# Attention: each quarter of relation parts sent ahead of the store and the guard rows, with its chain moved up in the engines' orders

## The chip, the cores and the metric

One core of a Trainium2 chip runs the whole program in one launch. The metric is the device time of the execution in microseconds. The parts of the core that matter here: PE (TensorE, matrix products), DVE (VectorE), ACT (ScalarE), POOL (GpSimd), and SP, which issues every DMA (copy between memories) of the stage that the change touches. Each engine runs its own list of instructions in the order in which the code was written; an instruction may wait for a semaphore, and everything behind it on that engine then waits too.

## The reference

The input is 2048 tokens of 128 numbers. First comes one global attention with 16 heads of size 8, then six layers of local attention and feed-forward. The change touches the global attention only:

```python
q = (x @ Wq.T + bq).reshape(b, s, h, hd)      # k and v likewise; x after a layernorm
attn_scores = jnp.einsum('bihd,bjhd->bhij', q, k) / scale
li = x @ rel_W[:, :d].T
lj = x @ rel_W[:, d:].T
logits = li[:, :, None, :] + lj[:, None, :, :] + rel_b
relation_probs = jax.nn.softmax(logits, axis=-1)          # 3 relations for each pair (i, j)
bias = jnp.einsum('bijk,hk->bhij', relation_probs, logical_bias)
gate = jax.nn.sigmoid(x @ gate_W.T + gate_b)
attn_scores = attn_scores + gate * bias
attn_weights = jax.nn.softmax(attn_scores, axis=-1)
out = jnp.einsum('bhij,bjhd->bihd', attn_weights, v)
```

## The kernel before

**Blocks, units, steps.** The 2048 queries are worked off in 16 blocks of 128. A block has two units, one for each half of the heads. A unit has 16 steps, one for each block of 128 keys. So the stage has 512 steps; the code writes them as 8 bodies of 64 steps, which are 4 units (`ul` 0 to 3) or 8 windows (`k`) of 8 steps (`o` 0 to 7). In each step PE computes scores for two tiles. Tile A (24 steps ahead, `LEAD`) serves only to find the largest score: DVE folds it into `colmax` (line 810, or 806 in the first step of a unit). Tile B is the scores proper: ACT takes the exponential (line 659) and PE multiplies it with the values in the step behind (line 570). A tile's scores come from queries and keys (line 528) and from relation parts (line 536).

**Guard rows.** When tile A has been through a unit, PE transposes `colmax` at steps 8 and 10 of the unit before (line 585), DVE makes the negated maxima in three bf16 parts (lines 851 to 861), PE transposes them (the event "guard" at step 13, line 588), DVE copies them to `guardT` (line 867) one step later, and SP writes them with two small DMAs into three rows of the queries `qst` (`guards`, line 993). The B tile of the next unit's first step cannot start without them: in `body` of PE,

```python
if jb == 0:
    pe.wait_ge(guard_dma, (it * 4 + ul + 1) * 16 * 2)
wait_slot(it, held["b", st])
queries_keys(tile_b, par, half, jb, GUARD_ROW + 3)
```

**Relation parts.** A block needs a tile `pst` of relation probabilities, made a quarter of 512 keys at a time. Quarter `n` is opened in one window and closed in the next. Its chain: ACT `clamp` (668), DVE `largest` (815), POOL `pair_args` (508), ACT `pair_exp` (680, 681) and `third` (675), POOL `total` (736, 739), DVE `recip` in four parts of 128 columns (823), POOL `scaled` (744), ACT `first_part` (688), POOL `low_part` (750). Then SP writes it out (`quarter_out`, line 971, one DMA of 512 KB to `p_parts`), waits until that has landed, and reads it back in another layout (`quarter_in`, line 984, eight DMAs of 128 KB to `pst`). The function `moved` issues both. PE waits for a quarter of the next block at steps 8 and 12 of a block's first unit and at steps 0 and 4 of its second (`wait_a`, quarters 0 to 3).

**What sets the order.** Nothing but the written order: in each `body` the window's offset `o` says behind which step an engine does its part of the chain, `unit_events` says at which step PE makes a transposition and DVE reads it a step later, and in SP's `body` the calls follow one another: `queries`, `store` (the finished block, line 1024), `moved`, `guards`, `moved`. SP stands still at the first of them whose semaphore is not there.

The trace writes one line for several equal instructions in a row (x8); a matmul in float32 shows as two.

Of the kernel before, what the change touches and what calls it, by code (L numbers as in the profile page):

```python
# [388 lines left out]
def attention(nc, io, keep):  # L389


    with ExitStack() as ctx:
# [17 lines left out]
        guard = sb("guard", [P, 2, 3, HH // 2], F32)  # L410
# [49 lines left out]
        EARLY = 7  # L460

        def unit_events(ul, first, last):

            ev = {}
            if not (first and ul == 0):
                ev[2] = "out"
                if ul % 2 == 0:
                    ev[4], ev[6] = "heads", "proj"
            if not (last and ul == 3):
                ev[8], ev[10], ev[13] = "max0", "max1", "guard"  # L470
            return ev

        def events_before(it, ul, step, first, last):
# [178 lines left out]
        @block.scalar  # L652
        def _(act):
            def exp_tile(b, st, first):
                act.wait_ge(b_done, b + 1)
                if not (first and st < 2):

                    act.wait_ge(pv_done, b - 1)
                act.activation(prob[:, st % 2, :], psS[:, slot_of("b", st)].rearrange("p a b -> p (a b)"), ACT.Exp)\  # L659
                   .then_inc(e_done, 1)  # L660

            def clamp(n, q, r, par):

                act.wait_ge(own_done, n // 4 + 1)
                if not (isinstance(n, int) and n < 2):
                    act.wait_ge(x_first, n - 1) if early(n - 2) else act.wait_ge(x_done, n - 1 - FIRST)
                    act.wait_ge(e2_done, n - 1)
                act.activation(top[:, r], f[:, 1, quarter(q)], ACT.Relu, bias=own[:, par, 1:2]).then_inc(u_done, 1)

            def third(n, r):  # L670

                act.wait_ge(top_done, n + 1)
                if not (isinstance(n, int) and n < 2):
                    act.wait_ge(pm_done, n - 1)
                act.activation(rec[:, r], top[:, r], ACT.Exp, scale=-1.0).then_inc(e2_done, 1)

            def pair_exp(n, r, par):

                act.wait_ge(x_first, n + 1) if early(n) else act.wait_ge(x_done, n + 1 - FIRST)
                act.activation(rel[:, r, 0], rel[:, r, 0], ACT.Exp, bias=own[:, par, 0:1])  # L680
                act.activation(rel[:, r, 1], rel[:, r, 1], ACT.Exp, bias=own[:, par, 1:2]).then_inc(re_done, 1)

            def first_part(n, r):

                act.wait_ge(pm_done, n + 1)
                if not (isinstance(n, int) and n < 2):
                    act.wait_ge(p_dma[r], n // 2 * (16 * PO))
                act.activation(stage[:, r, :, 0, :], rel[:, r], ACT.Copy).then_inc(hi_done, 1)

            def body(it, first=False, last=False):  # L690
                for st in range(4 * NB):
                    k, o, n, q, r, opens, closes = windows(it, st, last)
                    par = (k + EARLY) // 4 % 2
                    exp_tile(it * (4 * NB) + st, st, first)
                    if opens and o == 0:
                        clamp(n, q, r, par)
                    if opens and o == 2:
                        third(n, r)
                    if opens and o == 3:
                        pair_exp(n, r, par)  # L700
                    if closes and o == 5:
                        first_part(n - 1, 1 - r)

            for n in range(EARLY):
                clamp(n, n % 4, n % 2, n // 4)
                third(n, n % 2)
                pair_exp(n, n % 2, n // 4)
                if n >= 1:
                    first_part(n - 1, (n - 1) % 2)
            body(0, first=True)  # L710
            for it in range(1, 7):
                body(it)
            body(7, last=True)

        @block.gpsimd
        def _(pool):
# [8 lines left out]
            def pair_args(n, q, r):  # L725

                pool.wait_ge(top_done, n + 1)
                pool.wait_ge(hi_done, n - 1)
                pool.wait_ge(lo_done, n - 1)
                args_of(pool, n, q, r).then_inc(x_done, 1)  # L730
# [28 lines left out]
            def body(it, first=False, last=False):  # L759
                for k in range(8):  # L760
                    _, _, n, q, r, opens, closes = windows(it, 8 * k, last)
                    par = (k + EARLY) // 4 % 2
                    if opens:
                        pair_args(n, q, r)
                    if k % 4 == 0 and not (first and k == 0) and not (last and k == 4):

                        blk = it * 2 + k // 4
                        pool.wait_ge(b_done, blk * (2 * NB))
                        take_waits(pool, pool_waits)
                        diagonal(blk + 1, (k // 4 + 1) % 2)  # L770
                    if closes:
                        scaled(n - 1, 1 - r)
                    if opens:
                        total(n, r)
                    if closes:
                        low_part(n - 1, 1 - r)
                    if k % 4 == 0 and not last:

                        copy_own(it * 2 + 2 + k // 4, k // 4 % 2)
# [21 lines left out]
        def _(dve):  # L801
# [97 lines left out]
            def body(it, first=False, last=False):  # L899
                for st in range(4 * NB):  # L900
                    ul, jb = divmod(st, NB)
                    b = it * (4 * NB) + st
                    if jb == 1 and not (first and ul == 0):

                        dve.wait_ge(pv_done, b - 1)
                        dve.tensor_copy(outT[:].rearrange("p a b -> p (a b)"), psO[:, 0:2 * P]).then_inc(o_read, 1)
                    if not (last and st + LEAD >= 4 * NB):
                        al, ja = divmod(st + LEAD, NB)
                        a_max(b + LEAD, st, al, ja)
                    if jb > 0:  # L910
                        take(unit_events(ul, first, last), jb - 1, it, ul, first, last)
                    k, o, n, q, r, opens, closes = windows(it, st, last)
                    if opens and o == 1:
                        largest(n, q, r, (k + EARLY) // 4 % 2)
                    if closes and o in (0, 2, 3):
                        recip(n - 1, 1 - r, {0: 1, 2: 2, 3: 3}[o])
                    if opens and o == 7:
                        recip(n, r, 0)


            dve.memset(psO[:], 0.0).then_inc(zero_o, 1)
            for n in range(EARLY + 1):
                if n < EARLY:
                    largest(n, n % 4, n % 2, n // 4)
                if n < FIRST:
                    first_args(n)
                for part in range(4):
                    if 1 <= n and (n < EARLY or part == 0):
                        recip(n - 1, (n - 1) % 2, part)
                    a = 4 * (n - 2) + part  # L930
                    if 0 <= a < LEAD:
                        ul, ja = divmod(a, NB)
                        a_max(a, a - LEAD, ul, ja)
                        if a == 18:
                            read_m("max0", 0, -1, [0])
                        if a == 20:
                            read_m("max1", 1, -1, [0])
                        if a == 23:
                            read_m("guard", 2, -1, [5])
                if n < FIRST:  # L940
                    first_total(n)
# [6 lines left out]
            n = 20 * 7 + 20 - 3  # L948
# [6 lines left out]
        def _(sp):  # L955
# [47 lines left out]
            def body(it, first=False, last=False):  # L1003
                for ul in range(4):
                    blk = it * 2 + ul // 2
                    if ul % 2 == 0 and not (first and ul == 0) and not (last and ul == 2):

                        sp.wait_ge(b_done, blk * (2 * NB))
                        take_waits(sp, sp_waits)
                        queries(blk + 1, (ul // 2 + 1) % 2)  # L1010
                    if ul % 2 == 0 and not (first and ul == 0):
                        store(blk - 1, events_before(it, ul, 6, first, last) + 1)
                    moved(it, 2 * ul, last)
                    if not (last and ul == 3):
                        guards(events_before(it, ul, 13, first, last) + 1, (ul + 1) % 4)
                    moved(it, 2 * ul + 1, last)

            def store(blk, read):

# [765 lines left out]
```

## Time and profile before

| what | us |
|---|---|
| median of 3 runs (lowest to highest) | 3788.91 (3785.52 to 3793.87) |
| the profiled execution: its time | 3794.89 |
| the profiled execution: its span, first to last instruction | 3793.1 |
| global attention, from its first guard rows to its end | about 245 to 1560 of the span |
| PE busy over the span | 3143.8 (83%) |
| DVE, POOL, ACT busy over the span | 2479.8, 2292.4, 2071.4 |
| mean granted clock of TensorE | 0.936 |

Busy times are sums over a span whose stages have different limits, so the stage that the change touches has to be read by itself: first its busy times by window, then what PE waits for in it, then single instructions in order of time. A granted clock of 1.00 is 2.4 GHz, 0.50 is 1.2 GHz.

### The profile page before, as it was taken

The page shows a single profiled execution, that of the slowest core. Times are in us where ns is not written, and L with a number is a line of the kernel's source. Part 1 is how long each engine was busy: PE and PEld are TensorE (multiplying, and loading weights), DVE is VectorE, ACT ScalarE, POOL GpSimd, SP SyncE. Part 2 cuts the span into 40 slices and gives each one's busy share as a digit, 9 for nine tenths or more (in the row PEclk, how much of TensorE's full clock was granted, in tenths as well). Part 3 has the DMA queues.
Part 4 walks back from the last instruction along what each step waited for, and adds up shares of the span by engine and source line. Part 5 has one row for each costly group of instructions (what it writes and reads, how often), then busy time and mean ns, then how long its engine had stood idle before and what let it go on. Part 6 is the DMA issues. An engine that isn't in the chain of part 4 may idle for free. (4 is left out here: it accounts for less than half of the span.)

```text
span 3793.1 us, 121537 instructions
## 1 busy us (share of the span) xinstructions
PE 3143.8 (83%) x52983; PEld 2305.8 (61%) x52983; DVE 2479.8 (65%) x3404; ACT 2071.4 (55%) x2481; POOL 2292.4 (60%) x1606
## 2 busy tenths in 40 slices
PE   3169899899899998858888888888888888888885
PEld 2146677677677776636666666666666666666664
DVE  5456667677667776346676666766766766667664
ACT  2125555555555554426666666666666666666663
POOL 1334444444444543057777787777777777777773
PEclk7579999999999999979999999999999999999997
DMA  4344444445444444042222222322232222222221
GB/s 106 56 68 78 78 77 80 77 78 84 74 79 83 73 86 75 10 134 60 54 53 75 73 54 61 85 57 58 52 92 56 53 72 75 53 62 52 54 61 37
DMA packets 277483, 260.21 MB, mean 69 GB/s; under 512 B 106264, under 2 KB 220841, under 8 KB 276825
## 3 DMA queue, kind: packets, MB, share of 16 engines
q1 hardware_dynamic: 276232, 252.24, 31.3%
q8 instruction: 418, 6.85, 0.8%
q14 instruction: 113, 0.92, 0.1%
q10 hardware_dynamic: 720, 0.20, 0.0%
HBM read 98.30 MB, written 40.37 MB: 37 GB/s over the span
## 5 line engine op out<-in xcount | busy, mean ns | idle before, releaser
L659 ACT ACTIVATE prob<-psS 128x1024 f32<-128x1024 f32 x512 | 524.6, 1025 | 666.2 <-PE psS L536 664.5
L810 DVE TENSOR_TENSOR colmax<-psS,colmax 128x1024 f32<-128x1024 f32 x480 | 584.2, 1217 | 447.4 <-PE psS L536 447.2
L536 PE MATMUL psS<-diag,pst 128*128 128x64 bf16 x16384 | 596.2, 196 | 9.3 <-issue 9.3
L528 PE MATMUL psS<-qst,kst 48*128 48x128 bf16 (+1 forms) x8192 | 382.4, 224 | 257.6 <-DMA pst<-p_parts 187.1
L536 PEld LDWEIGHTS psS<-diag,pst 128*128 128x128 f16 x16384 | 530.3, 100 | 72.5 <-issue 21.2
L1263 PE MATMUL R<-wqkv,xsT 128*128 128x512 f32 x1152 | 557.5, 607 | 1.5 <-ACT qT L1399 1.1
L528 PEld LDWEIGHTS psS<-qst,kst 48*128 48x128 bf16 (+1 forms) x8192 | 241.6, 97 | 408.3 <-issue 157.3
L1527 POOL TENSOR_TENSOR pr<-pr,rnq 128x1024 f32<-128x1024 f32 x96 | 182.8, 1905 | 392.9 <-DVE pr L1608 392.9
L508 POOL TENSOR_TENSOR rel<-f,top 128x1024 f32<-128x1024 f32 x61 | 144.5, 2368 | 428.5 <-DVE top L815 428.0
L570 PE MATMUL psO<-prob,v 128*9 128x128 f32 x8192 | 329.3, 278 | 12.4 <-issue 11.8
L744 POOL TENSOR_TENSOR rel<-rel,rec 128x1024 f32<-128x1024 f32 x64 | 151.0, 2360 | 259.3 <-DVE rec L823 259.3
L1263 PEld LDWEIGHTS R<-wqkv,xsT 128*128 128x128 f32 x1152 | 199.0, 192 | 164.4 <-issue 162.8
L1484 POOL TENSOR_TENSOR rnq<-ssq,half 128x16 f32<-128x16 f32 x96 | 281.8, 2935 | 8.0
L1484 POOL TENSOR_TENSOR rnk<-ssq,half 128x16 f32<-128x16 f32 x96 | 281.4, 2931 | 8.0
L1330 PE MATMUL R<-w,xnT 128*128 128x341 f32 x384 | 176.6, 594 | 100.6 <-DVE xnT L1592 100.6
L1497 POOL TENSOR_TENSOR t<-t 128x1024 f32<-128x1024 f32 x96 | 227.2, 2367 | 35.2 <-DVE t L1548 35.2
L823 DVE RECIPROCAL rec<-tot 128x128 f32<-128x128 f32 x256 | 241.0, 942 | 4.0 <-POOL tot L739 4.0
L1554 DVE TENSOR_REDUCE ssq<-sq 128x16 f32<-128x1024 f32 x192 | 233.2, 1215 | 10.8 <-ACT sq L1417 3.7
L1545 DVE TENSOR_TENSOR t<-R,tab 128x1024 f32<-128x1024 f32 x192 | 228.4, 1190 | 18.0 <-PE R L1263 9.1
L1601 DVE TENSOR_TENSOR gs<-hs 128x341 f32<-128x341 f32 x96 | 49.6, 516 | 285.3 <-ACT hs L1448 285.3
L1434 ACT ACTIVATE kT<-R 64x1024 f32<-64x1024 f32 x192 | 195.5, 1018 | 69.2 <-PE R L1314 68.0
L1518 POOL TENSOR_TENSOR t<-t 128x1024 f32<-128x1024 f32 x96 | 225.7, 2351 | 10.6 <-DVE t L1548 10.6
(190 smaller groups left out, 6274.5 us busy)
## 6 DMA issues: line engine op xcount, KB each, us to landing
v<-vs SPq DMA_DIRECT2D x576, 128.0 KB, 2.4
pst<-p_parts SPq DMA_DIRECT2D x512, 128.0 KB, 5.0
p_parts<-stage SPq DMA_DIRECT2D x64, 512.0 KB, 3.1
v<-vs SPq DMA_DIRECT2D x384, 64.0 KB, 2.0
wqkv<-in_L_ffn_Wqkv SPq DMA_DIRECT2D x18, 512.0 KB
q_stack<-qpart SPq DMA_DIRECT2D x6, 512.0 KB
qst<-q_stack SPq DMA_DIRECT2D x32, 96.0 KB, 6.0
wo<-in_L_ffn_Wo SPq DMA_DIRECT2D x6, 512.0 KB
```

The lines of the kernel that those rows point to most:

```text
L528: pe.matmul(dst[:, hp, P * p:P * (p + 1)], kst[r, pair, P * jb:P * (jb + 1)], qst[r, par, pair, :], start=(p == 0), stop=False, skip_group ...
L536: last = pe.matmul(o, pst[:, par, g, P * jb:P * (jb + 1)], diag[:, par, g, h0:h0 + HH // 2, :], start=False, stop=(g == NG - 1), skip_grou ...
L570: last = pe.matmul(psO[32 * c:32 * c + HD + 1, P * s:P * (s + 1)], v9[:, jb, HH * half + hl, :], prob[:, jb % 2, col:col + P], start=(jb = ...
L659: act.activation(prob[:, st % 2, :], psS[:, slot_of("b", st)].rearrange("p a b -> p (a b)"), ACT.Exp)\
L810: dve.tensor_tensor(dst, src, dst, ALU.max).then_inc(a_read, 1)
L823: dve.reciprocal(rec[:, r, cols], tot[:, r, cols]).then_inc(rr_done, 1)
L1263: last = pe.matmul(R[bank][:, c, :], xsT[:, par, :], w[:, INNER * which + 512 * c:INNER * which + 512 * (c + 1)], start=True, stop=True)
L1484: pool.tensor_tensor(dst, ssq[:, i, :], half1[:, 0:LH], ALU.pow).then_inc(m["rn_done"], 1)
L1497: pool.tensor_tensor(t1[:, 1, :], t1[:, 1, :], t2[:, 1, :], ALU.add).then_inc(m["add_done"], 1)
L1518: pool.tensor_tensor(t1[:, 0, :], t1[:, 0, :], t2[:, 0, :], ALU.add).then_inc(m["q_added"], 1)
L1545: dve.tensor_tensor(o1, q, tb(2 * i, 0, LD), ALU.mult)
L1554: dve.tensor_reduce(ssq[:, i, :], sq[:].rearrange("p (h d) -> p h d", d=LD), AX.X, ALU.add)\
```

## The change

Nothing is added to the work and nothing taken away. On SP each `moved` now stands ahead of `store` and of `guards`. The chain of a quarter is pulled forward: three of the four `recip` parts go into the opening window (behind its steps 5, 6, 7), the fourth to step 0 of the closing one; POOL begins a window with `scaled`, and `low_part` comes ahead of `total` and of the block's `diagonal`; `first_part` goes from step 5 to step 2. The guard's transposition goes from step 13 to step 12.

```diff
@@ unit_events
-                ev[8], ev[10], ev[13] = "max0", "max1", "guard"
+                ev[8], ev[10], ev[12] = "max0", "max1", "guard"
@@ ACT, body
+                    if closes and o == 2:
+                        first_part(n - 1, 1 - r)
                     if opens and o == 2:
                         third(n, r)
                     if opens and o == 3:
                         pair_exp(n, r, par)
-                    if closes and o == 5:
-                        first_part(n - 1, 1 - r)
@@ POOL, body
+                    if closes:
+                        scaled(n - 1, 1 - r)
                     if opens:
                         pair_args(n, q, r)
+                    if closes:
+                        low_part(n - 1, 1 - r)
+                    if opens:
+                        total(n, r)
                     if k % 4 == 0 and not (first and k == 0) and not (last and k == 4):
...
                         diagonal(blk + 1, (k // 4 + 1) % 2)
-                    if closes:
-                        scaled(n - 1, 1 - r)
-                    if opens:
-                        total(n, r)
-                    if closes:
-                        low_part(n - 1, 1 - r)
@@ DVE, body
-                    if closes and o in (0, 2, 3):
-                        recip(n - 1, 1 - r, {0: 1, 2: 2, 3: 3}[o])
-                    if opens and o == 7:
-                        recip(n, r, 0)
+                    if closes and o == 0:
+                        recip(n - 1, 1 - r, 3)
+                    if opens and o >= 5:
+                        recip(n, r, o - 5)
@@ DVE, before the first body
-                    if 1 <= n and (n < EARLY or part == 0):
+                    if 1 <= n and (n < EARLY or part < 3):
@@ SP, body
+                    moved(it, 2 * ul, last)
                     if ul % 2 == 0 and not (first and ul == 0):
                         store(blk - 1, events_before(it, ul, 6, first, last) + 1)
-                    moved(it, 2 * ul, last)
+                    moved(it, 2 * ul + 1, last)
                     if not (last and ul == 3):
-                        guards(events_before(it, ul, 13, first, last) + 1, (ul + 1) % 4)
-                    moved(it, 2 * ul + 1, last)
+                        guards(events_before(it, ul, 12, first, last) + 1, (ul + 1) % 4)
```

SP, the first unit of a block in the middle of the stage (`x<-x_sb` is the store of a finished block, `p_parts` and `pst` a quarter's way out and back, `guardT` the guard rows), before:

```order
L961 DMA qst<-q_stack 48x8x128 x2
L1024 DMA x<-x_sb 128x128
L971 DMA p_parts<-stage 128x4x512
L984 DMA pst<-p_parts 16x8x512 x8
L993 DMA qst<-guardT 3x4x128 x2
L971 DMA p_parts<-stage 128x4x512
L984 DMA pst<-p_parts 16x8x512 x8
```

The same place now:

```order
L961 DMA qst<-q_stack 48x8x128 x2
L971 DMA p_parts<-stage 128x4x512
L984 DMA pst<-p_parts 16x8x512 x8
L1024 DMA x<-x_sb 128x128
L971 DMA p_parts<-stage 128x4x512
L984 DMA pst<-p_parts 16x8x512 x8
L993 DMA qst<-guardT 3x4x128 x2
```

The two guard DMAs (line 993) stood ahead of a unit's second quarter; now they stand behind its write (971), behind SP's wait for that write, and behind its eight reads (984).

POOL, one window without a new block (`rel`, `rec`, `tot` belong to a quarter's chain, `stage` holds what is sent), before:

```order
L508 TENSOR_TENSOR rel<-f,top 128x1024
L744 TENSOR_TENSOR rel<-rel,rec 128x1024
L736 TENSOR_TENSOR tot<-rel 128x512
L739 TENSOR_TENSOR tot<-tot,rec 128x512
L750 TENSOR_TENSOR stage<-rel,stage 128x2x512
```

The same window now:

```order
L744 TENSOR_TENSOR rel<-rel,rec 128x1024
L508 TENSOR_TENSOR rel<-f,top 128x1024
L750 TENSOR_TENSOR stage<-rel,stage 128x2x512
L736 TENSOR_TENSOR tot<-rel 128x512
L739 TENSOR_TENSOR tot<-tot,rec 128x512
```

The last link of the chain (750) moved from the end of the window to its middle, behind the next quarter's `pair_args` (508).

DVE, steps 11 to 15 of a unit, from the last instruction that makes the guard (861) over the folds of tile A (810) and the copy of the guard rows (867), before:

```order
L861 CAST guard<-gpart 128x3x2x4
L823 RECIPROCAL rec<-tot 128x128
L810 TENSOR_TENSOR colmax<-psS,colmax 128x1024 x3
L867 CAST guardT<-psM 24x128
L810 TENSOR_TENSOR colmax<-psS,colmax 128x1024
L823 RECIPROCAL rec<-tot 128x128
```

The same steps now:

```order
L861 CAST guard<-gpart 128x3x2x4
L810 TENSOR_TENSOR colmax<-psS,colmax 128x1024 x2
L867 CAST guardT<-psM 24x128
L823 RECIPROCAL rec<-tot 128x128
L810 TENSOR_TENSOR colmax<-psS,colmax 128x1024
L823 RECIPROCAL rec<-tot 128x128
```

The reciprocal behind the guard's making is gone from step 11, the guard rows are copied one fold earlier, and two reciprocals of the next quarter follow at steps 13 and 14.

## Rows read from the trace of the kernel before

**Rows 1.** Busy time by window (PE, weight load, DVE, ACT, POOL; clock; DMA), the attention stage.

```profile
245.00:1560.00 1315.00, 1188.93 (x31413) 928.17 (x31413) 915.87 (x1162) 685.65 (x772) 588.94 (x315) 0.97 0.43 76
```

**Rows 2.** What PE waits for in that stage: us in total, times, longest.

```profile
PE psS L528 <- DMA pst<-p_parts: 50.5, 15, 4.8
PE psS L528 <- DVE colmax L810: 33.2, 33, 1.5
PE psS L528 <- DMA qst<-guardT: 11.9, 24, 0.6
```

**Rows 3.** Timeline of PE, 883 to 910: start, us, what, [idle before it <- releaser].

```profile
883.22 0.40 PE L528 MATMUL psS<-qst,kst 48*128 48x128 bf16 x8
885.06 0.40 PE L528 MATMUL psS<-qst,kst 51*128 51x128 bf16 x8 [1.45 <-DVE colmax L810]
...
892.55 0.40 PE L528 MATMUL psS<-qst,kst 51*128 51x128 bf16 x8 [0.52 <-DMA qst<-guardT]
...
894.48 0.76 PE L528 MATMUL psS<-qst,kst 48*128 48x128 bf16 x16
...
897.46 1.11 PE L536 MATMUL psS<-diag,pst 128*128 128x64 bf16 x32
...
905.16 1.04 PE L528 MATMUL psS<-qst,kst 48*128 48x128 bf16 x16 [3.51 <-DMA pst<-p_parts]
...
909.32 1.11 PE L536 MATMUL psS<-diag,pst 128*128 128x64 bf16 x32
```

**Rows 4.** Timeline of SP, same stretch (start, us that issuing took).

```profile
889.87 1.55 SPq L993 DMA_DIRECT2D qst<-guardT  x2
891.60 0.39 SPq L971 DMA_DIRECT2D p_parts<-stage  x1
894.81 3.70 SPq L984 DMA_DIRECT2D pst<-p_parts  x8
```

**Rows 5.** Timeline of DVE, same unit from its step 8 on.

```profile
872.25 1.23 DVE L806 COPY colmax<-psS 128x1024 f32<-128x1024 f32 x1
...
876.72 0.74 DVE L815 SCALAR_TENSOR_TENSOR top<-f,own,top 128x512 f32<-128x512 f32 x1
...
882.98 0.94 DVE L823 RECIPROCAL rec<-tot 128x128 f32<-128x128 f32 x1
883.84 1.16 DVE L810 TENSOR_TENSOR colmax<-psS,colmax 128x1024 f32<-128x1024 f32 x1
```

**Rows 6.** Timeline of POOL, same window.

```profile
877.54 2.37 POOL L508 TENSOR_TENSOR rel<-f,top 128x1024 f32<-128x1024 f32 x1 [7.66 <-DVE top L815]
884.01 2.36 POOL L744 TENSOR_TENSOR rel<-rel,rec 128x1024 f32<-128x1024 f32 x1 [4.09 <-DVE rec L823]
...
888.92 2.14 POOL L750 TENSOR_TENSOR stage<-rel,stage 128x1024 f16<-128x1024 f32 x1
```

**Rows 7.** Timeline of ACT, same window.

```profile
877.74 1.02 ACT L659 ACTIVATE prob<-psS 128x1024 f32<-128x1024 f32 x1 [1.27 <-PE psS L536]
...
880.48 1.02 ACT L659 ACTIVATE prob<-psS 128x1024 f32<-128x1024 f32 x1 [1.19 <-PE psS L536]
...
887.46 1.05 ACT L688 ACTIVATE stage<-rel 128x1024 f16<-128x1024 f32 x1
```

**Rows 8.** Timeline of SP at the start of the stage, ahead of the first body.

```profile
231.35 5.21 SPq L984 DMA_DIRECT2D pst<-p_parts  x8
236.61 1.60 SPq L993 DMA_DIRECT2D qst<-guardT  x2
```

**Rows 9.** Timeline of PE, the first B tile behind those guard rows.

```profile
242.02 0.61 PE L528 MATMUL psS<-qst,kst 51*128 51x128 bf16 x8 [11.01 <-DMA qst<-guardT]
```

**Rows 10.** Timeline of PE behind the longest wait for relation parts.

```profile
732.44 1.04 PE L528 MATMUL psS<-qst,kst 48*128 48x128 bf16 x16 [4.84 <-DMA pst<-p_parts]
...
737.17 1.41 PE L536 MATMUL psS<-diag,pst 128*128 128x64 bf16 x32
```

**Rows 11.** Busy time by window behind the wait that ended at 905.16; clock, DMA share and GB/s last.

```profile
905.00:909.00 4.00, 3.84 (x73) 3.19 (x75) 1.23 (x1) 0.95 (x1) 3.03 (x3) 0.57 0.02 4
```

## The prediction

> **What bounds the kernel now.** I read the busy times of the attention stage first, then PE's waits in it, then one unit instruction by instruction. In the stage PE is busy 1189 of 1315 us at a granted clock of 0.97, every other engine at most 916 [rows 1]. PE sets the pace, so a change here is worth what it takes from or adds to PE's waits. Three are in its reach [rows 2]: 50.5 us for relation parts (15 waits, one for nearly each block: the fourth quarter, which comes last), 33.2 us for DVE's fold of tile A, and 11.9 us for the guard rows, about half a microsecond a unit. So even with all of it gone the change could not save more than 95.6 us and what the clock loses behind these waits.
>
> The unit that I follow has its step 8 at 872.25 on DVE [rows 5]. Its second quarter is a fourth one. There SP issues the guard rows at 889.87, then the quarter's write at 891.60, and 3.21 us later, once that has landed, the eight reads at 894.81 [rows 4]. The guard rows let PE go at 892.55, 2.68 us after their issue began. The quarter lets it go at 905.16, 10.35 us after the first of its reads was issued, and PE had then waited 3.51 us [rows 3].
>
> **The earlier quarter: what it saves.** In the changed kernel three reciprocals are done before the window, the fourth follows the tile of step 8 (872.25 + 1.23 + 0.94 = 874.4), and `scaled` takes 2.36 [rows 6], so it is done by 876.8, ahead of `largest`, which stands where it stood (876.72 to 877.46) [rows 5]. `pair_args` then runs as it does now, 877.54 to 879.91 [rows 6]. `first_part` follows the exponential that ends at 878.76, and takes 1.05: done at 879.81, with 0.67 left for `third` before the next exponential at 880.48 [rows 7]. So `low_part` can run from 879.91, takes 2.14 and ends at 882.05, where it now ends at 891.06 [rows 6]: 9.0 us earlier. I add 0.2 until SP issues the write (in [rows 4, 6] it is 0.54, but behind the guard rows) and 3.21 until it has landed: the reads start at 885.46, not 894.81. PE's need for that quarter stood 3.51 us before its landing, so 9.35 us ends the wait. All 15 go: -50.5 us.
>
> Behind such a wait PE is also slow: in the 4 us from 905 the granted clock is 0.57, near the lower level of 1.2 GHz [rows 11]. From the first matmul behind the wait to the relation parts of the following step it is 4.16 us (905.16 to 909.32); the same distance without a wait is 2.98 (894.48 to 897.46) [rows 3]. That costs 1.2 us. Behind the longest wait it is 4.73, which costs 1.75 [rows 10]. I take 1.5: 15 x 1.5 = -22.5 us.
>
> **The guard rows: what they cost.** They now stand in SP's list behind the eight reads. SP is free 3.7 us after the first read's issue [rows 4], at 889.2, and by then their data is there, since it is copied a step earlier than now. So they are issued about when they were, 889.2 against 889.87. The question is when they land. The trace has this very sequence once, ahead of the first body: eight reads from 231.35, guard rows from 236.61 [rows 8], and PE waits 11.01 us and goes on at 242.02 [rows 9]. That is 5.41 us after the guard's issue, not 2.68, and 10.67 us after the first read, close to the 10.35 after which a quarter's own last bytes were there. The small DMAs land with the reads in front of them. So in each unit PE's B tile goes on at 885.46 + 10.35 = 895.81 and not at 892.55: 3.26 us later. This difference holds already what the unit gains on the way, since the landing is set by step 8 and not by PE's arrival: without the reciprocal of step 11 DVE's next fold comes 0.86 earlier (883.84 back to 882.98) [rows 5], and of the 1.45 us of PE's wait at 885.06 [rows 3] about 0.6 stays, in which the guard's transposition, a step earlier now, finds room. PE then stands at 892.03 - 0.86 = 891.17, ready, and waits 4.6 us. A separate gain from the 33.2 us of rows 2 is thus not in the sum.
>
> How many units: 7 bodies with 4 units and one unit of the last body have a second quarter in front of their guard rows, 29. 29 x 3.26 = +94.5 us. And a wait of 4.6 us lies between the 3.51 and the 4.84 behind which the clock fell [rows 3, 10]: 29 x 1.5 = +43.5 us.
>
> The Trainium skill has the rule for this in "DMA: Bandwidth & Descriptors", section "Queues, rings and completion order": SP's DMAs share one ring on each DMA engine, and an engine takes the descriptors of a ring in order, so a small copy does not overtake the large ones ahead of it. It speaks against this order, and [rows 8, 9] agree with it. By the rule alone the sum would keep its sign.
>
> **Edits that I cost at nothing.** The reciprocals keep their number, and DVE is idle 399 us of the stage [rows 1]; at step 13 one now meets the guard's copy, which may hold up a fold by some tenths, but the wait for the guard rows that follows swallows it. The two more ahead of the first body lie under the 11.01 us there [rows 9]. `diagonal` comes later in its window behind POOL's other work; POOL is busy 589 of 1315 us [rows 1], and nothing needs it before step 8. If it were late by a step (2.6 us, 1315 over 512 steps), PE would lose that in each of 15 blocks, +39 us. `total` also comes later, and the first `recip`, with the folds of tile A behind it on DVE, waits for it; its two additions handle as many numbers as `pair_args`, so from 882.05 they end near 884.5, and the first `recip` now stands behind the fold of step 13, behind the B tile that starts at 885.06 [rows 3], 0.86 earlier with the change. So I take 0; without that cover a microsecond would be lost in each of 59 windows. The store goes behind a quarter; only the next block's result waits for it.
>
> **The sum.** -50.5 - 22.5 + 94.5 + 43.5 = +65 us. The profiled execution took 3794.9, so 3859.9. It is 6.0 above the median of the runs, which takes the forecast for the median to 3854 us.
>
> The bounds: the landing may come 9.4 to 11 us after the reads rather than 10.35, and the write's landing may take 3.1 to 4 us; together -1.1 to +1.5 us a unit, -32 to +44 us. The clock's price between 1.2 and 1.75 moves the sum by 14 waits more than now, -4 to +4 us.
>
> **Rivals.** *The guard rows overtake the reads* (the other side). Then they land 2.68 us after their issue, as at 889.87 to 892.55 [rows 3, 4]: 889.2 + 2.7 = 891.9, 0.65 us earlier than now, with a wait of 0.7 us and no fall of the clock. The sum is -50.5 - 22.5 - 29 x 0.65 = -92 us, 3697 us. For it speaks that SP issues them no later than today; against it the one place where the sequence occurs [rows 8, 9], where no other instruction stands between the guard's issue and PE's going on. It decides at (50.5 + 22.5) / 29 = 2.5 us: if each unit loses less than that behind its guard rows, the clock counted in, the kernel is faster. [...] Chance 0.11.
>
> *The guard wait comes but the clock stays up*, or the wait is so short that it hardly falls: -50.5 - 22.5 + 94.5 = +21.5, 3810 us. Against it speaks that both waits of this size shown here were followed by a slow step. Chance 0.09.
>
> *The chain moves up less than it says*, because one of its links now waits at its new place (`low_part` for `first_part`, or `first_part` for `scaled`, with exponentials behind it on ACT). Each microsecond that the write leaves later makes every guard row later by as much: at 2 us, 29 x 2 = +58 on top, 3912 us. The rows leave 0.1 us between `first_part` and `pair_args`, so it takes a slip elsewhere. Chance 0.08.
>
> **How the numbers follow.** The likeliest case, guard rows landing with the reads, has 0.72, with 3854 us and a range of its own from 3822 to 3890. The three rivals take the rest. The range that should hold the time in 8 of 10 is 3795 to 3892: it takes in the case without the clock's fall and leaves out the overtaking guard rows and the late chain. A measurement of this kernel tells 0.2%, 7.6 us, from no change. Faster than that is the first rival and a little of cases between, 0.13; within it 0.04; slower 0.83.
>
> **What would show it.** PE's waits for relation parts in the stage fall from 50.5 us to near nothing, whatever else happens. The wait for guard rows rises from 11.9 us to about 130, in some 29 waits of 4 to 5 us, each with a few microseconds of clock near 0.5 behind it, so that the stage's mean clock falls. SP issues a quarter's write about 10 us after the fold of step 8, and the guard rows right behind the eighth read. If instead the guard waits stay below 1 us, the step on the landing is wrong and the kernel is faster. If the waits for relation parts stay, the chain did not move.

## The result and the profile after

The changed kernel takes 3855.4 us (median of 4 runs, 3854.1 to 3859.3) where the kernel before took 3791.4 beside it (4 runs). The ratio is 1.0168, with a 95% interval from 1.0153 to 1.0183: slower by 1.7%.

PE's waits in the attention stage, as in [rows 2] (engine, line, waited for: us in total, times, longest), now read:

```profile
PE psS L528 <- DMA qst<-guardT: 126.0, 29, 5.4
PE psS L528 <- DVE colmax L810: 15.4, 38, 0.4
PE psS L536 <- issue: 11.8, 12, 2.0
PE psO L570 <- issue: 3.5, 6, 1.0
PE psS L528 <- issue: 3.1, 5, 1.3
```

The row for relation parts is gone, and the guard rows, a tenth as large before, are now the first: 29 waits of 4.3 us each. Below are two windows, as in [rows 11] and [rows 1] (the clock is the third number from the end): the first 4 us after one of the guard waits, then the stage up to 65 us later than in [rows 1]:

```profile
926.00:930.00 4.00, 3.69 (x68) 2.96 (x70) 2.31 (x3) 1.46 (x2) 0.14 (x1) 0.59 0.02 4
245.00:1625.00 1380.00, 1219.59 (x31548) 950.05 (x31549) 924.60 (x1162) 687.03 (x773) 593.10 (x315) 0.94 0.41 72
```

The last value product of the stage (line 570) ends at 1602.9 us in the kernel before and at 1662.0 now, so the stage is 59.1 us longer, and the window of [rows 1] stopped some steps short of its end. Up to these ends PE's busy time grew by 25 us on the same work (from 1231.0 to 1256.0), and the mean granted clock fell from 0.97 to 0.94.

One unit, from its step 8 on, in the timelines of DVE, POOL, SP and PE (the unit answers to that of [rows 3 to 6]):

```profile
902.82 1.23 DVE L806 COPY colmax<-psS 128x1024 f32<-128x1024 f32 x1
```

```profile
910.46 2.14 POOL L750 TENSOR_TENSOR stage<-rel,stage 128x1024 f16<-128x1024 f32 x1
```

```profile
912.76 0.38 SPq L971 DMA_DIRECT2D p_parts<-stage  x1
916.41 4.82 SPq L984 DMA_DIRECT2D pst<-p_parts  x8
921.28 1.55 SPq L993 DMA_DIRECT2D qst<-guardT  x2
```

```profile
914.93 0.40 PE L528 MATMUL psS<-qst,kst 51*128 51x128 bf16 x8 [0.43 <-DVE colmax L810]
...
921.43 0.40 PE L528 MATMUL psS<-qst,kst 48*128 48x128 bf16 x8
926.31 0.40 PE L528 MATMUL psS<-qst,kst 51*128 51x128 bf16 x8 [4.49 <-DMA qst<-guardT]
...
931.88 0.76 PE L528 MATMUL psS<-qst,kst 48*128 48x128 bf16 x16
```

`low_part` ends at 912.60, 9.78 us behind the start of the fold of step 8 (18.81 before), and the write leaves at once: the chain moved by the 9 us that were foreseen. PE's wait at step 13 shrank from 1.45 to 0.43. Then PE stands ready at 921.82 and goes on at 926.31: 9.90 us after the first read's issue, 5.03 after that of the guard rows. Two steps later it has used 5.57 us. In the unit before, behind a wait of only 0.52 us, they took 4.22, from 892.55 [rows 3] to this line:

```profile
896.77 0.76 PE L528 MATMUL psS<-qst,kst 48*128 48x128 bf16 x16
```

### The profile page after: what moved, and what is told of

Its sections match the earlier page's. It is cut to its first block and busy times, and to the rows that moved or that the text cites. A ratio compares the mean times of both kernels' runs of the same rounds, so it can differ in the third digit from the quotient of the medians.

```text
span 3852.9 us, 121537 instructions
## 1 busy us (share of the span) xinstructions
PE 3168.6 (82%) x52983; PEld 2324.0 (60%) x52983; DVE 2487.9 (65%) x3404; ACT 2071.5 (54%) x2481; POOL 2296.7 (60%) x1606
## 5 line engine op out<-in xcount | busy, mean ns | idle before, releaser
L536 PE MATMUL psS<-diag,pst 128*128 128x64 bf16 x16384 | 611.9, 198 | 11.8 <-issue 11.8
L536 PEld LDWEIGHTS psS<-diag,pst 128*128 128x128 f16 x16384 | 545.0, 101 | 74.5 <-issue 25.0
L1399 ACT ACTIVATE prT<-R 128x1024 f32<-128x1024 f32 x96 | 98.3, 1024 | 224.7 <-PE R L1284 224.7
```

Source lines behind the costliest of these rows:

```text
L536: last = pe.matmul(o, pst[:, par, g, P * jb:P * (jb + 1)], diag[:, par, g, h0:h0 + HH // 2, :], start=False, stop=(g == NG - 1), skip_grou ...
```

## The experiments

**Guard rows ahead of the second quarter again, all else as changed.**

```diff
+                    if not (last and ul == 3):
+                        guards(events_before(it, ul, 12, first, last) + 1, (ul + 1) % 4)
                     moved(it, 2 * ul + 1, last)
-                    if not (last and ul == 3):
-                        guards(events_before(it, ul, 12, first, last) + 1, (ul + 1) % 4)
```

> The changed kernel with one thing undone: SP issues the guard rows ahead of a unit's second quarter again; the chain stays moved up. Theory (the loss is the guard rows landing with the eight reads in front of them): the guard rows are issued when their copy is done, about 14.6 us after the fold of step 8, land 2.7 us later, ahead of PE's need, and PE's wait for them is near 0 of 126 us. The quarter's write then leaves only at 16.2 us, its reads land near 29.9 us, and PE needs them at 28.1: waits for relation parts of about 1.8 us in 15 blocks, 27 us. Time about 3730 us. Rival (the new order on DVE, POOL and ACT costs time by itself, and PE's guard wait only shows it): the time stays above 3810.

Measured: 3722.7 us, ratio to before 0.9835 (0.9805 to 0.9865). There is no row for guard rows any more, and less than half of the waits for relation parts is left:

```profile
PE psS L528 <- DMA pst<-p_parts: 21.5, 13, 3.9
PE psS L528 <- DVE colmax L810: 15.3, 38, 0.4
```

So the order in which SP sends the two is worth 3.3% of the time (1.0168 against 0.9835), and the chain's new order on DVE, ACT and POOL costs nothing that can be seen; it gains.

**Guard rows between the write and its reads.** SP's `moved` gets them as a call between `quarter_out` and `quarter_in`:

```diff
                     quarter_out(n, m % 4, m % 2, it * 2 + m // 4, m // 4 % 2)
+                if between:
+                    between()
...
                     quarter_in(n, m % 4, m % 2, it * 2 + m // 4, m // 4 % 2)
```

> The changed kernel with the guard rows issued between a quarter's write and its eight reads. Theory: they stand in front of the reads, so they land 2.7 us after their issue at about 14.6 us behind the fold of step 8, no wait; the reads begin at 16.2 instead of 13.4 us, land at 26.3, and PE needs them at 28.1: no wait for relation parts either. The gain foreseen for the chain then comes out whole: 50.5 us of waits, 22.5 of slow clock, 12 of guard waits, 18 of waits for DVE's fold, about 3688 us. Rival (the chain's new order costs by itself): above 3750.

Measured: 3717.0 us, 0.981 (0.979 to 0.983). Neither guard rows nor relation parts keep PE any more. 29 us of the gain foreseen are missing, and PE's waits show where about half of them are, in gaps for which the profile names no releaser:

```profile
PE psS L536 <- issue: 23.3, 24, 2.6
PE psS L528 <- DVE colmax L810: 15.3, 38, 0.4
PE psS L528 <- issue: 12.5, 11, 2.5
PE psO L570 <- issue: 6.7, 10, 1.3
```

These sum to 42.5 us, against 18.4 in the changed kernel and 28.8 before.

**Guard rows issued by ACT instead of SP.** The two DMAs move into ACT's list, behind the exponential of step 13, and leave SP's.

```diff
+                    ul, jb = divmod(st, NB)
+                    if jb == 13 and not (last and ul == 3):
+                        guard_rows(events_before(it, ul, 12, first, last) + 1, (ul + 1) % 4)
...
+                    act.dma_start(dst, guardT[12 * hp:12 * (hp + 1), :]).then_inc(guard_dma, 16)
```

> The changed kernel with the two guard DMAs issued by ACT behind the exponential of step 13, so in ACT's queue and not in SP's. Theory of the ring (a small DMA waits for what stands ahead of it in the same queue): they land 2.7 us after their issue although SP's eight reads are in flight, at about 922 us where the profiled unit needed 921.8; guard waits of half a microsecond to one, time about 3706. Rival (the 16 DMA engines are full, so it lands with the reads whatever the queue): guard waits stay at 4 to 4.5 us, time about 3855.

Measured: 3724.0 us, 0.9821 (0.9796 to 0.9847), a little over the forecast of the first theory, and 26 guard waits of 1.2 us:

```profile
PE psS L528 <- DMA qst<-guardT: 32.1, 26, 3.3
```

SP, ACT and PE of one unit:

```profile
445.26 4.27 SPq L996 DMA_DIRECT2D pst<-p_parts  x8
```

```profile
446.72 1.52 ACTq L690 DMA_DIRECT2D qst<-guardT  x2
```

```profile
452.65 0.40 PE L528 MATMUL psS<-qst,kst 51*128 51x128 bf16 x8 [1.49 <-DMA qst<-guardT]
```

From ACT's issue to PE's going on it is 5.93 us, not 2.68. So the theory as I had put it (a queue of its own lets the small DMA through) fell. But they were issued 1.46 us after the first read, with three reads or so in front of them, not eight (4.27 us for eight issues). Whether the queue or the earlier issue had helped, the next pair was made to tell.

**Guard rows on SP behind three, and behind six, of the eight reads.** In `quarter_in`:

```diff
                 for k in range(2):
                     for t in range(4):
+                        if rows and 4 * k + t == 3:
+                            rows()
```

> The changed kernel with the guard rows issued on SP behind the third of the eight reads instead of the eighth. It is the partner of the run with the guard rows on ACT, where they were issued about 1.5 us after the first read, so behind some three of them. Theory (what counts is the data already queued ahead of them, on whatever queue): they land 6 to 7.5 us after the first read is issued, against 7.2 to 7.7 with ACT's queue and 9.9 behind all eight; PE is ready about 5.4 us after the first read, so guard waits of 0.7 to 2 us in 29 units; clock hardly down; time 3735 to 3765 us. Rival (ACT's own queue is what helped): behind three reads on SP's queue the landing stays near 10 us, waits over 4 us, time near 3850.

> The same behind the sixth of the eight reads. Theory of the data ahead: landing about 8.6 us after the first read, guard waits of about 3.2 us in 29 units, with part of the fall of the clock, about 3840 us, so between the run behind three and the changed kernel (3855). Rival (a fixed delay behind any read): the same as behind three.

Measured: 3693.8 us behind three, 0.9743 (0.9711 to 0.9775), the fastest of all; 3799.8 us behind six, 1.0006 (0.9984 to 1.0027), as fast as before and some 40 us under the forecast. The guard waits of the stage, behind three and then behind six:

```profile
PE psS L528 <- DMA qst<-guardT: 2.4, 3, 1.0
```

```profile
PE psS L528 <- DMA qst<-guardT: 83.4, 29, 3.9
```

One of the few waits behind three shows the landing, SP first, then PE:

```profile
516.19 1.26 SPq L986 DMA_DIRECT2D pst<-p_parts  x3
517.50 1.54 SPq L995 DMA_DIRECT2D qst<-guardT  x2
519.08 3.50 SPq L986 DMA_DIRECT2D pst<-p_parts  x5
```

```profile
521.82 0.40 PE L528 MATMUL psS<-qst,kst 51*128 51x128 bf16 x8 [0.35 <-DMA qst<-guardT]
```

And behind six:

```profile
456.54 2.69 SPq L986 DMA_DIRECT2D pst<-p_parts  x6
459.27 1.55 SPq L995 DMA_DIRECT2D qst<-guardT  x2
```

```profile
465.40 0.55 PE L528 MATMUL psS<-qst,kst 51*128 51x128 bf16 x8 [3.16 <-DMA qst<-guardT]
```

Counted from the first read's issue, the guard rows let PE go after 5.63 us behind three reads, 8.86 behind six and 9.90 behind eight in the units shown; on average over all the waits it is 5.5 (3 waits), 8.8 (29) and 10.3 (29). The delay follows the reads ahead, and a fixed delay is out. Behind three on SP's queue it is even shorter than on ACT's queue, where SP went on issuing reads four to eight meanwhile: 7.39 us in the unit shown, 7.3 on average over 26 waits (6.1 to 11.0, wider than the 7.2 to 7.7 of the expectation). So ACT's queue is not what had helped there. My forecast for three was too high: only 3 units waited, and in the other 26 PE was ready no sooner than 5.4 us after the first read. The one for six was too high too: its waits came 2.9 us long instead of 3.2, and only 23 of the 29 were followed by a slow clock (see the last part).

The trace also has the records of single packets, 24 of 256 bytes for a pair of guard rows. In the kernel before, with no read in flight, they start 1.40 us behind the issue at 889.87, and PE goes on 0.41 us behind the last of them. In the units shown here the two times are 1.72 and 2.06 behind three reads, 3.25 and 1.95 behind six, 3.01 and 1.39 behind eight, 2.41 and 1.80 on ACT's queue. So the small copies are not only held back behind the reads: behind three reads their packets run about as early as alone, and the delay lies between the last packet and PE's going on.

**SP's new order alone, with the old chain and the guard at step 13.** The SP hunk of the change, applied to the kernel before.

> The kernel before with SP's new order alone: quarters ahead of store and guard rows, but the chain and the guard's step as before. Theory (a guard row lands with the reads, so each microsecond that the quarter leaves later is a microsecond for PE): the write leaves at 891.3 on the scale of the profiled unit of before, the reads at 894.5, the guard rows land at 904.8 where PE went on at 892.55; guard waits of about 12 us in 29 units, 356 us, less 73 for the relation parts, plus 50 for the clock, about 4120 us. Rival (the guard rows' landing does not hang on the reads): below 3860.

Measured in a single run: 4114.2 us. The guard waits of the stage:

```profile
PE psS L528 <- DMA qst<-guardT: 374.2, 31, 13.6
```

Of the 31 waits, 29 stand behind a second quarter, 12.6 us each; the two others (9.1 and 0.4 us) are those of the first and the last unit. The quarter leaves 9 us later than with the moved chain, and the guard rows follow it.

**The old chain with the guard rows between write and reads, and the guard at step 12.** SP as in the second experiment, on the kernel before.

> The chain as before, but SP's order of the run with the guard rows between write and reads, and the guard's transposition at step 12. Theory (the earlier chain is what earns the gain, the place of the guard rows decides whether it is kept): the write leaves as late as before, 19 us after the fold of step 8, and the guard rows now wait behind it: they land at about 22 us where PE went on at 20.3, +1.7 us in 29 units; the reads start about as before, so most of the waits for relation parts stay, 20 to 40 of 50 us. Time 3790 to 3820, no gain. Rival (SP's order with the guard rows in the gap of the write is what made those runs fast, the chain little): 3720 or less.

Measured: 3826.9 us, 1.0071 (1.0051 to 1.0092), slightly slower than before and a little over the range given:

```profile
PE psS L528 <- DMA qst<-guardT: 64.2, 29, 2.5
PE psS L528 <- DMA pst<-p_parts: 6.5, 5, 2.3
```

The guard waits are 2.2 us each. For relation parts PE waits only 6.5 us, less than I had foreseen, since the guard waits ahead of them use up the time. So SP's order does not make the fast runs; without the earlier chain it loses.

**Guard rows behind the first read.** The same edit as behind three, with `== 1`.

> The changed kernel with the guard rows issued behind the first of the eight reads. If only the data ahead counts, there is no wait for them, as behind three; SP now stands at the guard rows until their copy is done, at 14.6 us after the fold of step 8, with seven reads behind it, so the last reads land at about 26 us, still ahead of 28.1. Theory: 3695 to 3717, between the runs with none and with three ahead, which differ in PE's waits with no releaser at the end of the reads (42 against 27 us). Rival (something in the order behind three is special): the same 3717 as with none ahead.

Measured: 3715.0 us, 0.9774 (0.9748 to 0.98), with no guard waits, and 42.6 us of waits with no releaser (lines 528, 536 and 570, as above). It falls to the upper end of the theory's range, where the rival stands too: none ahead and one ahead can't be told apart. Three ahead is a little faster (0.9743 against 0.981 and 0.9774, with intervals that touch in the second case); of the 18 and 19 us between the spans (3691.5 against 3709.2 and 3710.7) 16 are in those gaps, 26.6 against 42.5 and 42.6. Behind three reads they read:

```profile
PE psS L536 <- issue: 13.4, 15, 2.1
PE psO L570 <- issue: 7.1, 9, 1.6
PE psS L528 <- issue: 6.1, 9, 1.3
```

Why they are shorter with three reads ahead stays open. The store's new place behind a quarter was not tried by itself.

## Why the prediction was right

**The chain.** The reads were to start 13.2 us behind the fold of step 8; they start at 13.6. All of the 50.5 us for relation parts went, as forecast. In the unit shown two small errors cancel: the write took 3.65 us to land, not 3.21, and the guard rows let PE go 0.45 us earlier behind the reads than forecast.

**The landing of the guard rows.** This was the step on which the sign hung, taken from the one place ahead of the first body where the sequence stood [rows 8, 9]. Forecast 10.35 us behind the first read, measured 9.90 in the unit shown and 10.25 on average over the 29 units (9.30 to 11.46), and over the stage the guard waits rose by 114.1 us while PE's waits for DVE's fold fell by 17.8. The sum, 96.3, answers to the +94.5 of the forecast, which had counted both as one. The runs with none, one, three, six and eight reads ahead show the cause, and the run with SP's order alone shows that each microsecond of the quarter goes into the guard rows: the 29 waits come to 364.7 us, 353 more than before, where 356 was worked out. That the small copies are held back in the queue is only part of the mechanism, as their packets behind three reads show; the landing, on which the sum was built, is as forecast.

**The clock.** Mis-sized a little: behind the 29 waits two steps take 5.97 us on average (5.31 to 6.72), against 4.22, so 1.75 us each and 50.6 us in all, where 43.5 was forecast. What went with the waits for relation parts can be read from the kernel before: behind the 15 waits two steps take 6.06 us on average, against 4.44 behind the one that left the clock at 1.00, so 24.3 us in all, where 22.5 was forecast. That one wait, of 2.90 us, shows that the prediction's two samples were not the rule for every wait.

**What the sum left out.** PE's gaps without a releaser fell from 28.8 to 18.4 us. With it the measured terms give 96.3 + 50.6 - 50.5 - 24.3 - 10.4 = +61.7; the spans of the profiled executions differ by 59.8 (3852.9 less 3793.1), the forecast was +65. That it came within a few us is in part luck, since the slow clock behind the guard waits was put 7.1 us too low, and the gaps, 10.4 us, were left out.

**The rivals.** That the guard rows overtake the reads is ruled out: behind eight, six and three reads their landing comes later the more reads stand ahead, and from another engine's queue it comes no sooner. The 5.03 us from issue to use in the unit above are nearly twice the 2.68 with nothing ahead. That the clock stays up holds behind none of the changed kernel's 29 waits (3.17 us and more), only behind some shorter ones (below). The chain's links did not slip.

## What to carry to other kernels

A small transfer that an engine needs soon has to be issued ahead of a large one, or far enough inside it: here two DMAs of 3 KB behind 1 MB came 9.9 us after the first of its reads, and behind three eighths of it 5.6. When a chain is moved up, look at what then stands behind its transfers in the same list; the gain (2.6% in the best order, 3693.8 us) and the loss (1.7%) differ only in where two small DMAs stand. Where a wait ends at a time that another chain sets, as here the landing, what the engine gains on the way to it only makes the wait longer.

## What the runs showed of the hardware

**The clock behind waits.** Behind six reads the guard waits spread from 1.2 to 3.9 us, and the clock fell behind some of them. Two of them, each by window behind the wait that ended at 465.40 (3.16 us) and at 508.06 (2.16 us):

```profile
465.00:469.00 4.00, 3.60 (x64) 2.79 (x66) 2.04 (x3) 1.19 (x2) 0.00 (x0) 0.57 0.05 10
508.00:512.00 4.00, 3.94 (x116) 3.27 (x120) 2.93 (x4) 1.81 (x3) 0.77 (x1) 1.00 0.43 55
```

Of the 29 waits all 18 from 2.87 us up were followed by slow steps (5.5 us for two, or more); of the eleven below, six were not (4.21 us, among them waits of 2.16 to 2.57 us), and five were, from 2.13 us on. The slow steps cost 31.6 us in all there, where they cost 50.6 in the changed kernel, and the stage's mean clock is 0.97. That is 19 of the 55.6 us between the two kernels; 42.6 are the waits themselves (83.4 against 126.0), and the gaps without a releaser take some back.

The length of the wait alone does not decide. In the run with the old chain 21 of 29 waits were followed by slow steps, the shortest of 1.72 us, while others of up to 2.47 us were not. In the kernel before, behind relation parts, PE and the clock behind a wait of 2.90 us and one of 1.49:

```profile
558.55 0.62 PE L528 MATMUL psS<-qst,kst 48*128 48x128 bf16 x16 [2.90 <-DMA pst<-p_parts]
558.00:562.00 4.00, 3.45 (x101) 2.83 (x102) 1.23 (x1) 1.03 (x1) 3.92 (x3) 1.00 0.02 4
991.20 1.03 PE L528 MATMUL psS<-qst,kst 48*128 48x128 bf16 x16 [1.49 <-DMA pst<-p_parts]
991.00:995.00 4.00, 3.80 (x66) 2.98 (x68) 1.22 (x1) 0.90 (x1) 3.38 (x3) 0.50 0.00 0
```

**PE's gaps at the end of a read burst.** In the changed kernel all 23 gaps over 0.2 us for which the profile names no releaser begin 8.1 to 11.0 us after the first of eight reads was issued, the last few microseconds of their transfer; in the kernel before all 26 begin 6.4 to 11.7 us after it. In the run with the guard rows between write and reads one lies in the middle of a step's relation parts:

```profile
531.11 0.84 PE L536 MATMUL psS<-diag,pst 128*128 128x64 bf16 x23
533.21 0.42 PE L536 MATMUL psS<-diag,pst 128*128 128x64 bf16 x9 [1.26 <-issue]
```

The operands of the last nine were there, as those of the first 23 were, so it looks as if the instructions were late. The DMA records bear this out. The page of the changed kernel lists a queue that brings instructions (packets, MB, share of 16 engines):

```profile
q8 instruction: 418, 6.85, 0.8%
```

In the attention stage it moves 255 packets of 16 KB, one for every 256 matmuls and weight loads of PE (65266). In the changed kernel each of the 23 gaps ends 1.23 to 1.91 us behind the end of such a packet, and in the kernel before each of the 26 ends 1.24 to 1.91 behind one; a time chosen at random in the stage lies 1.2 to 1.95 us behind one in 13 to 14 of 100 cases. The packets ahead of the gaps took 1.67 us (median), the others 1.06. In the gap above the packet runs from 530.06 to 531.76, and PE goes on at 533.21. So these gaps look like instructions that came late because their packet moved beside a burst of reads. No run moved the one against the other, so this is read from the traces and not shown by an experiment.

**A queue of its own does not protect a small DMA.** From ACT's queue it took 5.93 us beside SP's reads, against 2.68 with no read in flight [rows 3, 4]. The Trainium skill's "DMA: Bandwidth & Descriptors", in "Issuing engines are not separate DMA queues", says that DMAs of all issuing engines run on the same 16 DMA engines and interleave; this run agrees as far as SP's reads held up what ACT had issued.
